# Graph attention on one core: order of the first loads, and of ScalarE's work in the first band

## The edit

SyncE issues the rows (its halves of chunks 0 to 3) before the adjacency, and `a` behind the rows of chunk 0. ScalarE issues its halves of chunks 0 to 3 first, and in band 0 loads its half of a unit two units ahead, behind the gates' instruction and without waiting for it, and not four ahead. Chunk 2 gets its scale from GpSimd like the later chunks. Unit 0's gates are split, the first half on ScalarE and the second on VectorE; unit 1's two halves are moved apart. In ScalarE's order the ReLU of an odd unit stands straight behind its gates; normalising stands last behind an even unit, half a chunk before its old place. TensorE's `turn(2n+1)` moves from step 3 to step 4, and the first turns and products move as shown.

```diff
 sync:
             sp.dma_start(wext[:, 0:F], w).then_inc(w_in, 16)
+            for group in (0, 1):
+                load_x(sp, 0, group)
             for k in range(2):
                 sp.dma_start(a21[:, 1 - k:2 - k], a[k * F:(k + 1) * F, :]).then_inc(a_in, 16)
-            for k in range(EARLY):
+            for k in range(1, EARLY + AHEAD):
                 for group in (0, 1):
                     load_x(sp, k, group)
-            for group in range(4):
-                load_x(sp, EARLY, group)
-            for u in range(2):
+            for u in range(RAW_SLOTS):
                 load_unit(sp, 0, u, (0, 1))
-            for u in range(2, RAW_SLOTS):
-                for group in range(4):
-                    load_x(sp, EARLY + u - 1, group)
-                load_unit(sp, 0, u, (0, 1))
-            for k in range(EARLY + RAW_SLOTS - 1, CHUNKS):
+                if u >= AHEAD:
+                    for group in range(4):
+                        load_x(sp, EARLY + u, group)
+            for k in range(EARLY + RAW_SLOTS, CHUNKS):
                 for group in range(4):
                     load_x(sp, k, group)
 gpsimd:
-            pool.wait_ge(norm_ready, EARLY + 1)
-            pool.wait_ge(xt_ready, 2)
-            normalise(EARLY, 0)
-            normalise(EARLY, 1)
...
+            late_variances(EARLY)
+            link(nc.gpsimd.tensor_scalar(mean[:, EARLY * STEPS:(EARLY + 1) * STEPS], late_total[:, :], 0.5, None, ALU.mult))
+
+            pool.wait_ge(xt_ready, 2)
+            normalise(EARLY, 0)
+            normalise(EARLY, 1)
 scalar:
-            for k in range(EARLY):
+            for k in range(EARLY + AHEAD):
                 for group in (2, 3):
                     load_x(act, k, group)
...
-            deviations(2)
             normalise(1, 0)
...
+                def first_words(u, k, ready):
+                    act.wait_ge(raw_in[u], 64)
+                    words = slice(k * P, (k + 1) * P)
+                    nc.scalar.activation(gate[:, u, :, words], raw[:, u, :, words], ACT.Sign).then_inc(ready, 1)
+
+                def load_ahead(u):
+
+                    ahead = u + AHEAD
+                    if ahead >= RAW_SLOTS:
+                        act.wait_ge(gate_ready, ahead - RAW_SLOTS + 1)
+                    load_unit(act, ahead // UNITS, ahead % UNITS, (2, 3))
+
                 def first_band():
                     source_factors(0)
                     source_factors(1)
-                    load_unit(act, 0, 2, (2, 3))
+                    first_words(0, 0, first_gates)
+                    load_ahead(0)
                     relu(2)
                     relu(3)
+                    exp_rows(0)
+                    first_words(1, 0, first_gates)
+                    act.wait_ge(first_gates, 1)
+                    act.wait_ge(first_half, 1)
+                    act.sem_inc(gate_ready, 1)
+                    first_words(1, 1, gate_ready)
+                    load_ahead(1)
                     source_factors(2)
-                    exp_rows(0)
                     source_factors(3)
-                    form_gates(0, 0)
-                    load_unit(act, 0, 3, (2, 3))
...
                     relu(4)
-                    for u in range(2):
-                        load_next(0, u)
                     for u in range(2, UNITS):
                         form_gates(0, u)
-                        n = u // 2 + 1
-                        if u % 2 == 1 and 5 <= u <= 13:
-                            normalise(n, 0)
-                            normalise(n, 1)
+                        if u < UNITS - 1:
+                            load_ahead(u)
+                        n = u // 2
+                        if u == 3:
+                            relu(5)
                         if u == 4:
                             exp_rows(1)
-                        if u % 2 == 0 and 6 <= u <= 14:
-                            relu(2 * (u // 2))
-                        if u % 2 == 1 and 5 <= u <= 15:
-                            relu(2 * (u // 2) + 1)
-                        if u % 2 == 0 and 6 <= u <= 14:
-                            source_factors(2 * (u // 2 - 1))
-                            source_factors(2 * (u // 2 - 1) + 1)
-                        load_next(0, u)
+                        if u % 2 == 0 and u >= 6:
+                            relu(2 * n)
+                        if u % 2 == 1 and u >= 7:
+                            relu(2 * n + 1)
+                        if u % 2 == 0 and u >= 6:
+                            source_factors(2 * n - 2)
+                            source_factors(2 * n - 1)
+                        if u % 2 == 0 and 4 <= u <= 12:
+                            normalise(n + 1, 0)
+                            normalise(n + 1, 1)
+                        if u == UNITS - 2:
+                            load_ahead(u + 1)
+                        if u == UNITS - 1:
+                            load_ahead(u + 1)
+                            load_ahead(u + 2)
 vector:
+                def second_words():
+                    dve.wait_ge(raw_in[0], 64)
+                    words = slice(P, 2 * P)
+                    nc.vector.tensor_scalar(gate[:, 0, :, words], raw[:, 0, :, words], 0, None, ALU.is_gt)\
+                        .then_inc(first_half, 1)
...
-                            if n < CHUNKS and s < 2:
-                                statistics(n, s)
+                            if n > EARLY + 1 and n < CHUNKS and s == 1:
+                                statistics(n, 1)
+                            if n + 1 < CHUNKS and s == 7:
+                                statistics(n + 1, 0)
...
+                            if (c, s) in ((0, 4), (0, 5)):
+                                take_products(s - 2)
+                            if (c, s) == (0, 5):
+                                z_of_tiles(TILES, TILES, 4)
...
-                take_products(2)
-                take_products(3)
-                z_of_tiles(TILES, TILES, 4)
-                dve.wait_ge(gate_ready, 1)
+                seeds(EARLY)
+                second_words()
+                dve.wait_ge(first_gates, 1)
+                dve.wait_ge(first_half, 1)
 tensor:
                             if (c, u) == (0, 1):
+                                turn(4)
+                            if (c, u) == (0, 5):
+                                turn(5)
+                            if (c, u) == (0, 6):
                                 turn_z(1)
-                            if u == 3 and n < CHUNKS:
+                            if (c, u) == (1, 2):
+                                pe.wait_ge(r_ready, 2)
+                                products(4)
+                                products(5)
+                            if u == 4 and EARLY < n < CHUNKS:
                                 turn(2 * n + 1)
-                            if u == 7 and n < CHUNKS:
-                                if c == 0:
-                                    pe.wait_ge(r_ready, 2)
+                            if u == 7 and EARLY < n < CHUNKS:
                                 products(2 * n)
                                 products(2 * n + 1)
                             if u == 7 and n + 1 < CHUNKS:
```

More of the change, by code:

```diff
@@ L52, in graph_attention @@
     EARLY = 2
+    AHEAD = 2
     NORM = float(F) ** 0.5
@@ L149, in graph_attention @@
         z_ready, z_turned, r_ready, rt_ready = sem("z_ready"), sem("z_turned"), sem("r_ready"), sem("rt_ready")
-        first_gates, first_turned = sem("first_gates"), sem("first_turned")
+        first_gates, first_half, first_turned = sem("first_gates"), sem("first_half"), sem("first_turned")
         gate_ready, turned_ready = sem("gate_ready"), sem("turned_ready")
@@ L321, in late_variances @@
                 r = scale[:, part]
-                pool.wait_ge(seed_ready, n - EARLY)
+                pool.wait_ge(seed_ready, n - EARLY + 1)
                 for k in range(3):
@@ L613, in seeds @@
             def seeds(n):
-                dve.wait_ge(late_ready, n - EARLY)
+                dve.wait_ge(late_ready, n - EARLY + 1)
                 link(nc.vector.tensor_scalar(seed[:, :], late_var[:, :].bitcast(I32), 1, None, ALU.arith_shift_right))
@@ L640, in _ @@
             deviations(1)
-            for part in range(2):
-                statistics(2, part)
-            variances(2)
-            deviations(2)
+            for n in range(EARLY, EARLY + 2):
+                for part in range(2):
+                    statistics(n, part)
             common = links[0]
@@ L691, in turn_unit @@
                     return nc.vector.transpose(turned[:, chunk, :, half * UNIT:(half + 1) * UNIT], words)
+                def second_words():
[3 more added lines that the diff above has]
+                        .then_inc(first_half, 1)
                 def turn_first(k):
-                    dve.wait_ge(gate_ready if k == WB - 1 else first_gates, 2 if k == WB - 1 else 1)
```

(9 more changed lines are left out.)

## The program it belongs to

```
h  = max(layernorm(x), 0)                         # x: 8192 x 128
Wh = h @ W
s1 = Wh @ a[:128];  s2 = Wh @ a[128:]
e  = leaky_relu(s1[:, None] + s2[None, :], 0.2)   # 8192 x 8192
att = softmax(where(adj > 0, e, -9e15), axis=1)   # adj: 8192 x 8192 int32, 268 MB
out = x + elu(att @ Wh)
```

## Baseline

| | |
|---|---|
| Median of 3 runs | 1030.2 us (1029.03 to 1031.34) |
| The profiled execution: its own time | 1028.57 us |
| Its span in the profile | 1026.9 us |
| TensorE busy | 961.3 us (94%) |
| VectorE busy | 841.1 us (82%) |
| ScalarE busy | 531.6 us (52%) |
| GpSimd busy | 44.5 us (4%) |
| DMA | 280.73 MB, mean 273 GB/s |

### One profiled run, no edit

One profiled execution on the slowest core, in us unless ns is written; L12 is line 12 of the kernel. 1 busy time (PEld: TensorE's weight loads), 2 busy tenths in 40 slices (PEclk: granted clock), 3 DMA queues, 4 the chain that ended last, 5 costly groups with the idle time before them and its releaser, 6 DMA issues.

```text
span 1026.9 us, 21289 instructions
## 1 busy us (share of the span) xinstructions
PE 961.3 (94%) x8432; PEld 956.0 (93%) x8432; DVE 841.1 (82%) x838; ACT 531.6 (52%) x364; POOL 44.5 (4%) x117
## 2 busy tenths in 40 slices
PE   3558878999999999999999999999999999999996
PEld 3558878999999999999999999999999999999996
DVE  4446767899888898889888898889888898889885
ACT  3564556356545655456554655455554645546520
POOL 3122240000000000000000000000000000000000
PEclk9869999999999999999999999999999999999998
DMA  9999889999999999999999999999999999999800
GB/s 236 286 340 265 186 185 204 233 278 287 343 318 288 281 287 345 307 280 265 345 317 294 273 293 337 310 280 264 346 310 306 258 313 330 301 294 270 257 0 23
DMA packets 276945, 280.73 MB, mean 273 GB/s; under 512 B 9696, under 2 KB 272032, under 8 KB 276896
## 3 DMA queue, kind: packets, MB, share of 16 engines
q1 hardware_dynamic: 141136, 145.05, 52.9%
q10 hardware_dynamic: 135760, 135.05, 48.8%
HBM read 275.84 MB, written 4.23 MB: 273 GB/s over the span
## 4 chain that ended last, share of the span: by engine, by line
PE 88%; issue 4%; DVE 2%; ACTq 2%; ACT 2%; DMA 1%; SPq 1%
PE ps L973 86%; ACTq L192 2%; PE ps L945 2%; ACT gate L444 1%; DMA xs<-in_x 1%; PE ps L935 1%; DVE weights L701 1%; DVE big L691 1%; SPq L183 0%; PE ps L982 0%; ACT big L408 0%; DVE big L797 0%; DVE stats L590 0%; DVE big L808 0%; DVE obuf L811 0%
## 5 line engine op out<-in xcount | busy, mean ns | idle before, releaser
L973 PE MATMUL ps<-wh,weights 128*128 (+1 forms) x8192 | 926.1, 276 | 12.8 <-DVE weights L701 12.8
L973 PEld LDWEIGHTS ps<-wh,weights 128*128 128x128 f32 x8192 | 924.2, 193 | 14.0 <-issue 7.9
L701 DVE SCALAR_TENSOR_TENSOR weights<-big,beta 128x1024 f32<-128x1024 f32 x512 | 645.7, 1273 | 131.9 <-PE ps L973 130.0
L444 ACT ACTIVATE gate<-raw 128x4096 uint8<-128x4096 int32 x127 | 460.2, 3624 | 426.0 <-DVE big L691 405.2
L691 DVE STREAM_TRANSPOSE big<-gate 128x1024 int32<-128x1024 int32 x127 | 157.1, 1237 | 14.4 <-ACT gate L444 14.4
L945 PE MATMUL ps<-wext,big 128*128 128x130 f32 x128 | 21.1, 318 | 22.6 <-issue 16.3
L945 PEld LDWEIGHTS ps<-wext,big 128*128 128x128 f32 x128 | 18.8, 226 | 24.4 <-issue 19.4
L471 ACT ACTIVATE big<-ps,rden 128x128 f32<-128x128 f32 x56 | 23.1, 413 | 12.2 <-issue 12.2
L654 DVE TENSOR_TENSOR wh<-ps,wh 128x512 f32<-128x512 f32 x16 | 10.8, 675 | 18.9 <-ACT beta L420 18.9
L472 ACT ACTIVATE big<-ps,rden 128x128 f32<-128x128 f32 x56 | 23.5, 420 | 0.0
L536 ACT ACTIVATE big<-big 128x512 f32<-128x512 f32 x2 | 1.3, 630 | 33.7 <-DVE big L797 33.7
(11 more groups left out here) (90 smaller groups left out, 104.9 us busy)
## 6 DMA issues: line engine op xcount, KB each, us to landing
raw<-in_adj ACTq DMA_DIRECT2D x256, 512.0 KB, 10.8
raw<-in_adj SPq DMA_DIRECT2D x256, 512.0 KB, 10.5
xs<-in_x SPq DMA_DIRECT2D x28, 128.0 KB, 11.7
out_x<-obuf SPq DMA_DIRECT2D x28, 128.0 KB, 10.7
big<-r_rows SPq DMA_DIRECT2D x6, 512.0 KB, 13.1
xs<-in_x ACTq DMA_DIRECT2D x4, 128.0 KB, 3.4
out_x<-obuf SPq DMA_DIRECT2D x4, 64.0 KB, 1.7
out_x<-obuf ACTq DMA_DIRECT2D x4, 64.0 KB, 1.9
```

The lines of the kernel that those rows point to most:

```text
L444: nc.scalar.activation(gate[:, u % GATE_SLOTS, :, :], raw[:, u % RAW_SLOTS, :, :], ACT.Sign)\
L701: nc.vector.scalar_tensor_tensor(weights[:, v % WT_SLOTS, :], rbc[:, half, :], beta[:, bass.ds(jt, 1)], turned_bytes[:, chunk, v // QUAD, ...
L973: ins = nc.tensor.matmul(acc[half][:, t // BANK_TILES, t % BANK_TILES, 0:FD], weights[:, u % WT_SLOTS, t * P:(t + 1) * P], moving, start=s ...
```

## A guess before measuring

Bound by loads and order up to 79.72 us, a chain across engines to 183.81, then TensorE. First weighing 13.6, cycles 1.8, last cycle 0.8, clock -1.6: 14.6 us off 1030.2, so 1015.6 us; range 1010 to 1020.5.

## Measured

New time over old: 0.9867, so faster.

| | before | after |
|---|---|---|
| Median of 4 runs | 1030.6 us (1029.03 to 1031.34) | 1015.34 us (1014.64 to 1019.63) |
| Ratio | | 0.9867, 95% interval 0.9851 to 0.9883 |
| The profiled execution, its span | 1028.57, 1026.9 us | 1015.67, 1014.0 us |
| TensorE's wait for weights in all | 12.8 us | 8.0 us |

What follows compares the result with a forecast made beforehand.

Steps and rivals of the forecast that it cites:

- The place of the gain: All gain or loss lies before chunk 6's step 3 is weighed at 183.81 us and passes on unshortened.
- The way from unit 4's gates: From unit 4's gates to chunk 1's step 3: 10.1 us instead of 18.77, order alone giving 8.7 us.
- When unit 4 lands: Unit 4's data, for which its gates wait, lands at 56.0 us, not 60.95: 4.95 us gained.
- the 0.8 to 1.3 MB saved: Fewer bytes of later units travel with unit 4's loads, worth 2.6 to 4.2 us at 306 GB/s.
- SyncE's own pace: SyncE's queue, at 0.147 MB/us as before, is through its 8.46 MB up to unit 4 at 57.4 us.
- What the start hides: First weighing at about 28 to 30 us; up to 10 us later would be hidden behind unit 4.
- The cycle: Chunks 1 to 4, between weighings of step 3: 20.6 us, normalising waiting for GpSimd's scale; 1.8 us won in all.
- rival A: GpSimd's scale is no wait: cycles of 18.3 us, no clock loss, 1003 us in all; chance 0.18.
- The last cycle: Chunk 5, without normalising: 17.4 us of TensorE work against 18.26, 0.8 us won.
- The clock: TensorE's idle 3.2 us in one piece per cycle: two clock falls of 1.62 where there was one, 1.6 us lost.
- The sum: All terms together: 14.6 us off, giving 1014.0 us for the profiled execution and 1015.6 against the median.
- the 2.5 that I took: VectorE's half of unit 0's gates, 2048 words, takes 2.5 us, costed at nothing as hidden behind unit 4.

Runs made afterwards that it cites:

- e1: Changed kernel with VectorE making the seed ahead of step 3's transpose from chunk 1 on, not behind step 4's weighing: 1008.9 us.
- e8: e1 with SyncE's loads of the rows of chunks 6 and 7 moved behind units 7 and 8: 1000.83 us.
- e6: Changed kernel with the second half of unit 0's gates back on ScalarE, VectorE making none: 1017.7 us.
- e5: Changed kernel with all loads as before the change, ScalarE four units ahead in band 0, every engine's new order kept: 1023.58 us.
- e7: Changed kernel with normalising, from chunk 1 on, last behind the odd unit's gates and ReLU, not behind the even unit's: 1009.45 us.
- e4: Changed kernel with ScalarE in band 0 again loading its half of a unit four units ahead, not two: 1017.31 us.
- e3: Changed kernel with SyncE's loads of the rows of chunks 6 and 7 moved from ahead of unit 4 to behind units 5 and 6: 1011.41 us.
- e2: Changed kernel with the seed made one step later from chunk 1 on: 1020.1 us.
- e9: e8 with exp_rows(1) and chunk 3's normalising put ahead of unit 4's gates on ScalarE: 1001.67 us.

## Looking back

### Why the prediction was right, step by step

**The place of the gain: right.** From the first step 3 on, and in the seven bands, nothing changed; the span is shorter by just what the weighing at 183.81 moved, 12.9 us.

**The way from unit 4's gates: right.** 10.1 us were forecast, 10.7 came (59.03 to 69.74), and 10.0 to 10.7 in e1 to e8, whatever the loads did. The 0.6 is the clock. `exp_rows`, the normalisings and the hand-over took 2.6 us (62.55 to 65.14), 0.3 less than forecast; the turn and step 7 took 4.60 us and not the 3.68 of before, at a mean clock of 0.51, nearly all at the lower level of 1.2 GHz, where before it was 0.65. In e1, with 0.62, they took 3.91.

```profile
65.14:69.74 4.60, 4.59 (x22) 4.60 (x23) 0.00 (x1) 4.60 (x5) 0.00 (x0) 0.51 1.11 284
```

**When unit 4 lands: too early.** 56.0 was forecast, with ends of 53 and 60.95; it was 59.03, a gain of 1.9 us and not 4.95. The step that failed is "the 0.8 to 1.3 MB saved": nothing was saved. By 59.03 the queues had moved as many bytes as before by 60.95, 281 GB/s for 59.03 us, 16.6 MB:

```profile
0.00:59.03 59.03, 29.08 (x189) 27.28 (x189) 35.82 (x95) 24.90 (x39) 27.46 (x64) 0.89 1.03 281
```

Of these 16.6 MB 1.8 are more than unit 4 needed, as many as before; the prediction left 0.5 to 1 MB. ScalarE's queue had moved all of its half of unit 5 (7.34 MB, where 6.29 were needed), and SyncE's 0.75 MB beyond its half of unit 4 (9.21 for 8.46). Before it was 1.28 and 0.50 MB.

The prediction also reads the row of 60.95 wrongly: the wait of before didn't end with the DMA. The last part of unit 4 had landed by 60.1 (issued at 41.27, 18.9 us), and ScalarE was held until 60.85 in issuing a load of its own, as the chain of before shows:

```profile
raw<-in_adj SPq DMA_DIRECT2D x1, 512.0 KB, 18.9
...
59.32 1.53 ACTq L192
...
60.95 3.62 ACT gate L444
```

So of the 1.9 us 0.8 are that hold, which the change takes away, and unit 4 landed only 1.1 us earlier. The rate did rise, from 272 to 281 GB/s: between 10 and 20 us the queues moved 324 GB/s for 285, between 20 and 30 us 281 for 217, 1.0 MB more in all, but from 30 to 60 us only 289 for 306, which is half of that less again.

The prediction's second way, SyncE's own pace (57.4), was nearer. By the page "DMA: Bandwidth & Descriptors" of the Trainium skill (Queues, rings and completion order) it had estimated 62 us, too late. The rule of equal turns itself agrees with the trace: from 30 to 40 us the two queues moved 1437 and 1423 packets, as the profile counts them. But SyncE's, with rows of x among them, were larger, 1.67 MB against 1.42, and the estimate had taken equal turns for equal bytes.

**What the start hides: right for this kernel.** The first weighing came at 29.50 (28 to 30 forecast), and the 11.71 us for which ScalarE then waits at unit 4 cover it. e6's profile agrees; its times, 2.4 us longer, don't settle it. As a claim for any loads it would be wrong: e5.

**The cycle: right, and shown.** 20.6 us forecast, 20.53 measured twice, with the wait for GpSimd at 9.76 (9.8 forecast). e1 and e7 take the wait away in two ways and give 18.5, rival A's 18.3. The first cycle has its 20.45 from another cause, unit 6's late DMA, which was not foreseen and cost little: in e5, where unit 6's gates wait for no DMA, this cycle takes 20.52 us too. The last cycle took 17.52 (17.4).

**The clock: half right.** Two falls were forecast, one came, of 1.58 us (1.62). With the 3.33 us gap it fell in one cycle of three in the changed kernel, e4 and e6, in two in e5 and in none in e3; with e2's 3.65 us in two of three. By the page "TensorE: Matmul & The Clock Gate" of the Trainium skill (Part 1) activity releases a throttle that is there by default; the falls agree, their number had to be guessed.

**The sum.** Chunk 6's step 3 was forecast at 66.1 + 4 x 20.6 + 3.2 + 17.4 = 169.1 and came at 170.88. The errors are 3.0 for unit 4 and 0.6 for the way, against 1.6 for the clock and 0.2 elsewhere. The 15.3 us of the medians are 2.4 above those of the two profiled executions: single executions scatter by up to 5 us, and the start of unit 4's gates alone by 3.4 in four profiles. The median of 1015.34 being so near to 1015.6 is in part luck.

### What to carry to other kernels

When instructions are put in an earlier place, ask what makes their inputs and when; an in-order engine that waits holds all that is queued behind it, and here making a seed of two 0.17 us instructions 2.1 us earlier was worth 6.4 us, nearly half as much as the change. Where two queues share the DMA engines, loads taken out of one are replaced by later loads of the other: moving bytes behind the late transfer (e3, e8) brought it forward, to 53.52 and 52.05, outside the 56.64 to 60.04 of like runs. And test an edit at the next wait too: of e3's 5.5 us four tenths were taken back by the next units, and of e9's 6.6 nearly all. And a place that hides a delay in one kernel needn't in the next: e1 loses 1.1 us at a hold in issuing that cost the changed kernel nothing.

### What the runs showed of the hardware that was not expected

- VectorE's 2048 words from int32 to uint8 took 1.22 us, not the 2.5 that I took:

```profile
21.44 1.22 DVE L713 TENSOR_SCALAR gate<-raw 128x2048 uint8<-128x2048 int32 x1
```

  That is the rate of the earlier trace rows and better. The page "VectorE: DVE Perf Modes" of the Trainium skill (Mode 2×_2P) gives two results a cycle for an instruction with one tensor source, such as `tensor_scalar`, between tensors in SBUF; the trace agrees, with 1.7 elements a ns for an integer source and a byte result too. ScalarE took 1.91 us for as many.

- GpSimd's 8-element operations take 0.20 us, and 1.05 to 1.26 us in certain places. In the chain of e1's cycle the two slow ones lie beside two weighings:

```profile
90.87 2.44 DVE L724 SCALAR_TENSOR_TENSOR weights<-big,beta 128x1024 f32<-128x1024 f32 x2
91.01 1.16 POOL L320 TENSOR_TENSOR root<-scale 128x8 f32<-128x8 f32 x1
...
92.25 1.12 POOL L321 TENSOR_TENSOR root<-root,late_var 128x8 f32<-128x8 f32 x1
```

  A chain of 14 such operations is 4.8 to 5.8 us by how many weighings it meets. This was read from the places where it happens, and no run here tested it.

- A unit is complete later than its queues' bytes alone say. By 55.44 us SyncE's queue had moved 8.46 MB, as much as stands in it up to and with its half of unit 4, and ScalarE's 7.10, more than the 6.29 that it needed; the gates started at 59.03. Either bytes of unit 5 went ahead of the last ones of unit 4, or the landing is told later than the bytes move, or both: which, the views don't tell.

```profile
q1 hardware_dynamic: 7634, 8.46, 57.4%
q10 hardware_dynamic: 6721, 7.10, 45.1%
```

  (Queue, packets, MB, share, from 0 to 55.44; q1 is SyncE's.)
